# A four-batch SSM block with a quantised ffn on one core: first batch loaded in quarters and normalised by VectorE, parts of the weight preparation and one low part moved between engines, every engine's order written anew

## The edit

- The first batch is loaded in four DMAs of two token tiles in place of two of four, and its statistics wait for quarters. VectorE normalises it with `tensor_scalar` (multiply by rstd1, add nmr1); ScalarE did that. It has a semaphore of its own, `xn0_ready`.
- The row sums of W_out come from four ScalarE copies with an accumulator; a VectorE reduction made them.
- Of the ffn weight chain, the error, the product of tie and step, the mend and the unscaling go from VectorE to GpSimd. The mend is now two subtractions where it was one fused instruction, so that GpSimd has five instructions for VectorE's four.
- The low part of y for batch 0, chunk 3 goes from VectorE to GpSimd.
- All four compute engines have their calls in a new order, and every product gets a new PSUM slot.

```diff
-YLO_DVE = frozenset({(0, 3), (1, 3), (2, 3), (3, 3), (3, 1)})
+YLO_DVE = frozenset({(2, 3), (3, 3), (1, 3), (3, 1)})
@@
-        X_AT = [[5, 3, 0, 5], [5, 3, 3, 0], [0, 2, 0, 2], [5, 3, 5, 3]]
+        X_AT = [[0, 2, 5, 2], [5, 3, 5, 0], [0, 2, 5, 1], [0, 2, 5, 2]]
...                                     (Z_AT, TN_AT, TD_AT, S_AT, CB_AT, OUT_AT, FFN_AT likewise)
@@ SyncE
-            for g in range(2):
-                sp.dma_start(x_of(0)[:, tiles(g), :], x_tiles(0, g * HT, HT)).then_inc(in0_loaded[g], 16)
+            for i in range(4):
+                sp.dma_start(x_of(0)[:, 2 * i:2 * i + 2, :], x_tiles(0, 2 * i, 2)).then_inc(in0_loaded[i], 16)
@@ GpSimd
+            def ffn_error():
+                pool.wait_ge(wstep, 5)
+                ffn_link(pool.tensor_tensor(w_tmp, wq8, w_ffn_nat, ALU.subtract))
+            def ffn_half():
+                pool.wait_ge(wstep, 8)
+                ffn_link(pool.tensor_tensor(w_tmp, w_tmp, w_tmp2, ALU.mult))
+            def ffn_mend():
+                pool.wait_ge(fstep, 2)
+                ffn_link(pool.tensor_tensor(w_ffn_nat, wq8, w_tmp, ALU.subtract))
+                pool.wait_ge(fstep, 3)
+                ffn_link(pool.tensor_tensor(w_tmp, w_ffn_nat, w_tmp, ALU.subtract))
+                pool.wait_ge(fstep, 4)
+                pool.tensor_tensor(blocks(w_tmp), blocks(w_tmp), per_block(w_s64), ALU.mult).then_inc(wd_ready, 1)
@@ GpSimd order, first batch
             prepare_b()
+            centre_w_out()
+            ffn_error()
             w_in_low()
             conv_tap0(0, 0)
+            rstd_1(1, 0)
             dequantise(0, 0)
             conv_tap0(0, 1)
-            rstd_1(1, 0)
             conv_tap0(0, 2)
+            gate(0, 0)
             rstd_1(1, 1)
-            gate(0, 0)
+            ffn_half()
+            gate(0, 1)
+            conv_tap0(0, 3)
+            gate(0, 2)
             make_bias()
-            conv_tap0(0, 3)
-            gate(0, 1)
-            gate(0, 2)
-            centre_w_out()
+            ffn_mend()
             add_bias(0, 0)
+            dequantise(0, 1)
             y_low(0, 0)
             gate(0, 3)
-            w_out_low()
-            dequantise(0, 1)
             y_low(0, 1)
             conv_tap0(1, 0)
             y_low(0, 2)
-            rstd_1(2, 0)
-            add_bias(0, 1)
+            w_out_low()
+            y_low(0, 3)
             conv_tap0(1, 1)
...
@@ ScalarE
+            def w_out_sums():
+                act.wait_ge(w_out_loaded, 16)
+                for c in range(NCH):
+                    act.activation(w_out_f[:, c, :], w_out_f[:, c, :], ACT.Copy,
+                                   accum_out=w_out_sum[:, c:c + 1]).then_inc(w_out_summed, 1)
-            normalise(0, 0)
-            normalise(0, 1)
             xn_high(0, 0)
+            b_exponential()
             xn_high(0, 1)
-            b_exponential()
-            w_in_high()
             mask_b()
+            w_out_sums()
             tap_3(0, 0)
             tap_0(0, 0)
+            w_in_high()
...
@@ TensorE, first batch
             warm(30)
+            t_norm(0, 0)
             warm(26)
-            t_norm(0, 0)
             t_norm(0, 1)
+            x_half(0, 0)
             pe.wait_ge(xn_lo_ready, 1)
...
@@ TensorE, near the end
             pe.wait_ge(taken, 20)
-            pe.wait_ge(tap1_done, 16)
-            z_half(3, 2)
+            z_half(3, 3)
...
-            z_half(3, 3)
-            pe.wait_ge(y_ready, 14)
-            cb_product(3, 2)
...
@@ VectorE
+            def normalise_first(g):
+                dve.wait_ge(nmr1_ready, g + 1)
+                for t in range(g * HT, (g + 1) * HT):
+                    dve.tensor_scalar(xn_of(0)[:, t, :], x_of(0)[:, t, :], rstd1[:, t:t + 1], nmr1[:, t:t + 1],
+                                      ALU.mult, ALU.add).then_inc(xn0_ready, 1)
-            def w_out_sums():
-                dve.wait_ge(w_out_loaded, 16)
-                dve.tensor_reduce(w_out_sum[:, :], w_out_f, AX.X, ALU.add).then_inc(w_out_summed, 1)
-            def ffn_error():
-                link()
-                chain(dve.tensor_tensor(w_tmp, wq8, w_ffn_nat, ALU.subtract))
-            def ffn_tie_step():
-                link()
-                chain(dve.tensor_tensor(w_tmp, w_tmp, w_tmp2, ALU.mult))
-            def ffn_mend():
-                link()
-                chain(dve.scalar_tensor_tensor(w_tmp, w_tmp, -2.0, wq8, ALU.mult, ALU.add))
-            def ffn_unscale():
-                link()
-                dve.tensor_tensor(blocks(w_tmp), blocks(w_tmp), per_block(w_s64), ALU.mult).then_inc(wd_ready, 1)
@@ VectorE order, end of batch 3
             y_product(3, 0)
+            take(2, 5)
+            y_product(3, 1)
             take(2, 6)
-            finish(1, 1)
-            y_product(3, 1)
-            take(2, 7)
+            xd_low(3, 0)
             y_product(3, 2)
+            take(2, 7)
             y_product(3, 3)
             y_low(3, 1)
             y_low(3, 3)
+            finish(1, 1)
             take(3, 0)
```

More of the change, by code:

```diff
@@ L167, in build @@
         sinv = cbank[:, 3 * nbn:4 * nbn]
-        in0_loaded = [sem(f"in0_loaded{i}") for i in range(2)]
+        in0_loaded = [sem(f"in0_loaded{i}") for i in range(4)]
         x_loaded = sem("x_loaded")
@@ L277, in groups, with wait_xn @@
             return LAST_GROUPS if b == LAST else GROUPS
+        def wait_xn(eng, b, n):
+            if b == 0:
+                eng.wait_ge(xn0_ready, n)
+            elif b > 0:
+                eng.wait_ge(xn_ready, NT * (b - 1) + n)
         def scaled_of(b, i):
@@ L514, in _ @@
             gate(1, 0)
+            dequantise(1, 0)
+            rstd_1(2, 0)
+            conv_tap0(1, 3)
             gate(1, 1)
             rstd_1(2, 1)
-            conv_tap0(1, 3)
+            add_bias(0, 1)
             gate(1, 2)
             rstd_2(0, 0)
-            dequantise(1, 0)
             scale_g(0, 0)
             gate(1, 3)
+            dequantise(1, 1)
             add_bias(1, 0)
             y_low(1, 0)
-            dequantise(1, 1)
-            conv_tap0(2, 0)
             y_low(1, 1)
             y_low(1, 2)
+            conv_tap0(2, 0)
             rstd_2(0, 1)
+            scale_g(0, 1)
+            add_bias(1, 1)
             conv_tap0(2, 1)
+            conv_tap0(2, 2)
             gate(2, 0)
-            scale_g(0, 1)
-            conv_tap0(2, 2)
             rstd_1(3, 0)
-            add_bias(1, 1)
+            gate(2, 1)
+            add_bias(2, 0)
             conv_tap0(2, 3)
-            gate(2, 1)
             gate(2, 2)
@@ L540, in _ @@
             dequantise(2, 0)
-            gate(2, 3)
-            add_bias(2, 0)
-            add_bias(2, 1)
             rstd_2(1, 0)
             scale_g(1, 0)
+            add_bias(2, 1)
+            gate(2, 3)
+            y_low(2, 0)
+            add_bias(3, 0)
             dequantise(2, 1)
-            y_low(2, 0)
+            y_low(2, 1)
             conv_tap0(3, 0)
-            y_low(2, 1)
             y_low(2, 2)
             conv_tap0(3, 1)
+            conv_tap0(3, 2)
+            add_bias(3, 1)
             gate(3, 0)
+            conv_tap0(3, 3)
             scale_g(1, 1)
-            conv_tap0(3, 2)
+            gate(3, 1)
             dequantise(3, 0)
-            conv_tap0(3, 3)
-            gate(3, 1)
-            add_bias(3, 0)
+            gate(3, 2)
             rstd_2(1, 1)
-            add_bias(3, 1)
             rstd_2(2, 0)
+            scale_g(2, 0)
+            gate(3, 3)
             dequantise(3, 1)
-            gate(3, 2)
             y_low(3, 0)
-            gate(3, 3)
             y_low(3, 2)
-            scale_g(2, 0)
             scale_g(2, 1)
@@ L769, in _ @@
             tap_0(1, 2)
             tap_3(1, 3)
+            tap_0(1, 3)
             square(0, 0)
-            tap_0(1, 3)
             silu_x(1, 1)
+            xd_high(0, 1)
+            silu_z(1, 1)
+            silu_x(1, 2)
+            normalise(2, 0)
+            silu_x(1, 3)
             square(0, 1)
+            silu_z(1, 2)
+            s_high(1)
+            normalise(2, 1)
             square(0, 2)
-            silu_z(1, 1)
-            normalise(2, 0)
-            silu_x(1, 2)
             square(0, 3)
-            silu_z(1, 2)
@@ L781, in _ @@
-            silu_x(1, 3)
             moments(0, 0)
-            normalise(2, 1)
+            xn_high(2, 0)
             silu_z(1, 3)
[L785 to L788, removed]
             square(0, 4)
             square(0, 5)
+            norm_2(0, 0)
+            xn_high(2, 1)
+            xd_high(1, 0)
             y_high(1, 0)
-            tap_3(2, 0)
-            tap_0(2, 0)
-            xd_high(1, 0)
+            square(0, 6)
+            square(0, 7)
@@ L795, in _ @@
             y_high(1, 1)
             y_high(1, 2)
+            tap_3(2, 0)
+            moments(0, 1)
+            tap_0(2, 0)
             tap_3(2, 1)
-            square(0, 6)
+            y_high(1, 3)
             tap_0(2, 1)
[L800 to L804, removed]
```

(239 more changed lines are left out.)

341 lines of the change are left out of this document (141 added, 200 removed).

## The computation

```python
xn = layernorm(x)                                   # no affine
# mixer on xn
xi, z = split(xn @ W_in.T)                          # 512 + 512 columns
xc = silu(causal_conv4(xi) + conv_b)
h[t] = 0.95 * h[t-1] + xc[t]
y = h * ((xc @ W_x.T)[..., 16:] @ exp(B_log).T) * silu(z)
a = layernorm(xn + y @ W_out.T) * ln_g + ln_b
# ffn on xn: both operands rounded to 6-bit floats with one scale per block of 32
f = mxq(xn) @ mxq(ffn_w).T + ffn_b
out = x + a + f
```

## Where the time went without the edit

| | before |
|---|---|
| median of 3 runs | 227.53 us (226.86 to 228.23) |
| profiled execution, its own time | 225.39 us |
| its span | 223.3 us |
| PE (TensorE) busy | 201.2 us (90%) |
| DVE (VectorE) busy | 198.8 us (89%) |
| POOL (GpSimd) busy | 176.7 us (79%) |
| ACT (ScalarE) busy | 148.4 us (66%) |
| mean granted TensorE clock | 0.993 |

### Profiler output for the unedited kernel

The page is one execution under the profiler, slowest core; times in us unless marked ns, Lnnn a source line. Parts: engine busy times, 40 slices in busy tenths (PEclk is TensorE's granted clock), DMA queues, the critical chain, the costliest instruction groups (busy, mean ns, idle before and its releaser), DMA issues.

```text
span 223.3 us, 3592 instructions
## 1 busy us (share of the span) xinstructions
PE 201.2 (90%) x1276; PEld 168.5 (75%) x1276; DVE 198.8 (89%) x274; ACT 148.4 (66%) x243; POOL 176.7 (79%) x117
## 2 busy tenths in 40 slices
PE   7759679859999999999999999999999999986990
PEld 7648458526699888786689986896889969776990
DVE  2899999999988999798999899789988999877784
ACT  2399679767865688377979852649958754374731
POOL 1406699879999778878799959969999988489493
PEclk9999999999999999999999999999999999999997
DMA  6995100000000000003200220000000002200045
GB/s 209 275 330 167 47 0 0 1 0 3 0 0 4 0 0 0 3 1 99 89 3 1 94 97 0 0 3 0 0 0 3 1 0 97 91 5 0 22 169 188
DMA packets 10809, 11.18 MB, mean 50 GB/s; under 512 B 680, under 2 KB 10152, under 8 KB 10792
## 3 DMA queue, kind: packets, MB, share of 16 engines
q1 hardware_dynamic: 9520, 9.96, 13.7%
q10 hardware_dynamic: 1272, 0.99, 1.6%
HBM read 6.76 MB, written 4.19 MB: 49 GB/s over the span
## 4 chain that ended last, share of the span: by engine, by line
PE 61%; DVE 16%; ACT 7%; issue 6%; POOL 6%; DMA 2%; POOLq 0%; DVEq 0%; ACTq 0%
PE work L896 13%; PE work L897 12%; PE work L898 12%; PE work L987 6%; PE work L992 6%; PE work L988 5%; PE work L892 4%; ACT rows L641 3%; DVE xc L1307 3%; PE work L952 2%; DVE bn L1248 2%; DVE hy_rows L1345 2%; DVE y_lo L1349 2%; DVE xn_lo L1297 2%; POOL xc L384 2%
## 5 line engine op out<-in xcount | busy, mean ns | idle before, releaser
L896 PE MATMUL work<-xn_hi,w_in_lo 128*128 128x512 f32 x128 | 51.4, 402 | 6.3 <-DVE xc L1307 3.4
L897 PE MATMUL work<-xn_lo,w_in_hi 128*128 128x512 f32 x128 | 50.1, 391 | 0.0
L898 PE MATMUL work<-xn_hi,w_in_hi 128*128 128x512 f32 x128 | 49.9, 390 | 0.0
L1307 DVE SCALAR_TENSOR_TENSOR xc<-work,cw,xc 128x1023 f32<-128x1023 f32 (+1 forms) x32 | 40.4, 1271 | 2.4 <-ACT tap L677 2.1
L391 POOL TENSOR_TENSOR hy_rows<-hy_rows,sz 128x1024 f32<-128x1024 f32 x16 | 32.0, 1999 | 8.5 <-ACT sz L684 5.9
L1334 DVE TENSOR_TENSOR_SCAN hy_rows<-cbank,xc 128x1024 f32<-128x1024 f32 x16 | 36.3, 2276 | 0.4 <-ACT xc L688 0.4
L384 POOL TENSOR_TENSOR xc<-xc,tap 128x1021 f32<-128x1021 f32 x16 | 32.6, 2036 | 4.5 <-DVE xc L1307 4.3
L896 PEld LDWEIGHTS work<-xn_hi,w_in_lo 128*128 128x128 f32 x128 | 24.0, 188 | 15.3 <-DVE xc L1307 4.3
L987 PE MATMUL work<-w_out_lo,y_hi 128*128 128x256 f32 x128 | 32.0, 284 | 0.0
L988 PE MATMUL work<-w_out_hi,y_hi 128*128 128x256 f32 x128 | 31.4, 280 | 0.0
L670 ACT ACTIVATE xc<-work,cb,cw 128x1024 f32<-128x1024 f32 x16 | 19.3, 1206 | 13.7 <-PE work L898 13.7
(11 more groups left out here) (94 smaller groups left out, 463.6 us busy)
## 6 DMA issues: line engine op xcount, KB each, us to landing
y<-rows SPq DMA_DIRECT2D x7, 512.0 KB, 2.9
rows<-L_attn_x SPq DMA_DIRECT2D x4, 512.0 KB, 3.6
rows<-L_attn_x SPq DMA_DIRECT2D x2, 1024.0 KB, 10.4
rows<-L_attn_W_in SPq DMA_DIRECT2D x2, 512.0 KB, 9.3
rows<-L_attn_W_out SPq DMA_DIRECT2D x1, 512.0 KB, 12.2
rows<-L_ffn_weight ACTq DMA_DIRECT2D x1, 256.0 KB, 5.7
xc<-L_attn_B_log ACTq DMA_DIRECT2D x1, 256.0 KB
y<-rows SPq DMA_DIRECT2D x1, 256.0 KB, 2.3
```

The lines of the kernel that those rows point to most:

```text
L896: pe.matmul(dst, w_lo, m_hi, start=first, stop=False)
L897: pe.matmul(dst, w_hi, m_lo, start=False, stop=False)
L898: return pe.matmul(dst, w_hi, m_hi, start=False, stop=last)
L1307: dve.scalar_tensor_tensor(xc[:, c, back:], banks(X_AT[b][c])[:, 0:SEQ - back], cw[:, c, k:k + 1], xc[:, c, back:], ALU.mult, ALU.add).the ...
```

## A guess before measuring

TensorE was taken to bound 60 to 194.8 us and VectorE the stage before; gains of 0.7 + 0.2 + 1.7, about 2.6 us off 227.5, gave 224.9 us, range 221.8 to 228.5.

## Measured

The edit cost 0.92% of the run time.

The changed kernel took 229.18 us (median of 10 runs, 226.62 to 230.7), the kernel before 226.81 us (10 runs, 225.92 to 229.91). The ratio is 1.0092, 95% interval 1.0053 to 1.0130: slower by 0.9%, where 1.1% faster was forecast. The profiled execution took 227.3 us with a span of 225.3, against 225.39 and 223.3 before. It is the second shortest of the ten, so the profile shows 2 us of loss, and eight of the other executions were longer, by 1.1 to 3.4 us.

What follows compares the result with a forecast made beforehand.

Steps and rivals of the forecast that it cites:

- The step that failed: Start: quarter loads and earlier normalisation bring first low parts perhaps 0.5 us forward; VectorE's fullness leaves 0.2 us gain.
- The first stage: 15.5 to 60 us, VectorE setting the pace: its work falls by about 1.9 us net, 0.7 us counted.
- One price: First stage: eight normalisations of 256 columns added to VectorE, about 0.21 us each, 1.7 us.
- The end: 194.8 to 209 us: last z projection ahead of batch 2's last four output tiles returns 1.7 of 2.7 us idle.
- The strongest way to the other side: GpSimd's 6.5 us extra delays W_out's low part; TensorE stands some 4 us, 229.3 us; slower by over 0.5%: 0.18.
- TensorE sets the middle of the kernel: 60 to 194.8 us: TensorE idle only 0.9 of 134.8 us, so new orders and PSUM slots can't win much.

Runs made afterwards that it cites:

- all warm-ups ahead: Changed kernel, four DMAs kept, with all 56 warm-up transposes ahead of the first real ones: 228.65 us, ratio 1.0090 to the kernel before.

## Looking back

### Why the prediction was wrong

**The main cause.** The first batch, loaded in four DMAs instead of two, is complete later, and the whole kernel starts later. With two DMAs put back and all else kept, the changed kernel took 225.21 us instead of 229.18, 0.9914 (0.9877 to 0.9951) of the kernel before instead of 1.0092. The four DMAs put alone into the old kernel made it 1.0150 (1.0076 to 1.0224). In the profiles the data of the last tiles ended VectorE's waits at 9.25 to 11.53 us where ScalarE issued its loads as usual, and there was no wait at all at 6.2 to 6.4 us with two.

The median shows twice the loss of the profiles: the profiled execution of the changed kernel took 227.3 us, close to its shortest, and that of the kernel with two DMAs 225.45. The ten executions with four DMAs lie between 226.62 and 230.7 us, the nine with two between 224.13 and 225.45. How late the last quarter landed in the executions without a profile is not known; in the three profiles in which it can be read, of kernels with four DMAs and ScalarE's loads as usual, it was 9.25, 10.04 and 11.53 us.

**The step that failed: the prediction had the quarter loads and the earlier normalisation bring the first low parts of the normalised tokens perhaps 0.5 us forward, and counted 0.2 us of gain for it.** Only the first quarter came sooner, at 3.6 us instead of 4.45. The prediction had no term for when the last one lands. In the changed kernel's VectorE order the first low part stands behind the normalisation of all eight tiles, so the last arrival counts, and that moved the other way by 3 us and more. The sign of this term was wrong, and the loads alone cost 4.0 us by the medians, against a whole forecast gain of 2.6. Nor did the normalisation on VectorE bring anything forward: with two DMAs put back the first projection started at 16.18 us, where it had been 15.58 before.

What delayed the last quarter is settled in part. With ScalarE's loads held until the first quarter had landed it came at 8.3 us instead of 9.25, and the kernel took 1.0033 (1.0008 to 1.0058) of the time before instead of 1.0092. So some of the delay is traffic that the two earlier-issued DMAs had been ahead of: the last of four was issued at 2.2 us, behind ScalarE's from 1.5 us on, the last of two at 1.2. The Trainium skill, "DMA: Bandwidth & Descriptors", section "Issuing engines are not separate DMA queues", says that transfers started by different engines run on the same 16 DMA engines and interleave; the trace agrees, with 0.86 MB of the batch's queue and 0.26 MB of ScalarE's moved between 2 and 6 us, where the old kernel moved 1.10 and 0.22. Why two DMAs of 512 KB finish before others of their queue eat into them, and four of 256 KB do not, stays open.

**The first stage: 0.7 us forecast for VectorE's lighter load, and none seen.** The prediction had VectorE lighter by 1.9 us and counted 0.7 of it. One price was too low: four normalisations on VectorE took 1.35 us where 0.85 was counted, 1.0 us for the eight, and that alone is more than the 0.7. With two DMAs the second four took 2.34 us, with a multiplication on GpSimd from 13.33 to 14.65 us in their middle. GpSimd's steps of 512 columns took 1.1 to 1.3 us where 1.3 was counted.

The stage's order then gave away what TensorE won in idle time. From the first projection to the end of the last matmul (15.58 to 217.5 us before, 16.18 to 217.65 in the changed kernel with two DMAs) TensorE was idle for 10.9 us in the one and 8.2 in the other, 2.7 less, and was busy for 191.0 and 193.2, 2.2 more, for the same matmuls. About half of those 2.2 us are clock. In the kernel with two DMAs TensorE stood for 2.45 us from 37.6 us on, waiting for the silu of z chunk 1, and the profile then shows about 3 us at a granted clock of 0.50, the lower of its two levels of 1.2 and 2.4 GHz; 512-column matmuls took 0.63 us there and 0.39 at full clock. By the tables that wait belongs to the new PSUM slots: z chunk 2 goes where chunk 1 was and has to wait until that is read, where it had followed chunk 0; no run altered the slots. That silu in its turn stood behind GpSimd's first gate, here in the changed kernel:

```profile
38.89 2.00 POOL hy_rows L400
40.98 1.03 ACT sz L725
```

The chain of what ended last runs there almost without a break over GpSimd, from the error of the ffn weight at 24.71 us, 1.11 us that VectorE used to do, to this gate. With two DMAs the gate started at 36.92 us and before the change at 37.14, so the stage was ahead by no more than 0.2 us at that point. No run gave the ffn steps back to VectorE.

Nor is the clock alone to blame: with batch 2's statistics moved behind the second scan the clock stayed at 1.00, 1.1 us of busy time went away, and 1.0 us of idle time came back; the kernel took 225.34 us against 225.21. So what paces this stage is, as far as these runs show, the chain over VectorE, GpSimd and ScalarE with their full loads, and not TensorE's clock or the place of one instruction.

**The end: 1.7 us forecast, 0.8 measured, and the wait behind it was read wrongly.** The prediction read TensorE's wait for the low parts of y as the price of a late last silu, and expected 1.7 of 2.7 us back from moving the last z projection ahead of batch 2's last tiles. The waits for the last silu and y product (0.44 and 0.40 us) did go away. But the wait for the low part of y, which fell from 1.89 to 0.63 us, had another cause, in lines of the kernel before:

```profile
199.17 1.80 DVE L1349 TENSOR_TENSOR y_lo<-hy_rows,y_hi 128x1024 fp32r<-128x1024 f32 x1
199.85 3.37 POOL L432 TENSOR_TENSOR rows<-rows,g_rows 128x1024 f32<-128x1024 f32 x1
200.90 3.40 DVE L1349 TENSOR_TENSOR y_lo<-hy_rows,y_hi 128x1024 fp32r<-128x1024 f32 x1
```

This subtraction usually takes 1.2 us. The second took 3.40 and ended 1.1 us after GpSimd's multiplication had. Had it taken 1.2, it would have ended at about 202.1 us, before TensorE's wait began at 202.46 (an estimate from these rows). So by the profile the 1.89 us were the price of GpSimd's instruction beside it. In the changed kernel one of the two multiplications stands earlier and the other began only at 204.78, and the last low part took 1.21 us; the low part ahead of it took 2.70, beside a subtraction on GpSimd. So the prediction's reason carries 0.84 us of the waits that went away, and GpSimd's instruction moved out of the way carries most of the other 1.26; no run moved the one without the other.

The term was also mis-sized since the new orders opened another wait. The sum of batch 1's second half moved behind the low parts of y, just ahead of an operand that TensorE needs. The timeline of VectorE, GpSimd and TensorE in the changed kernel:

```profile
204.89 3.41 DVE L1414 TENSOR_TENSOR rows<-rows 128x1024 f32<-128x1024 f32 x1
208.22 1.27 DVE L1406 TENSOR_TENSOR rows<-work,rows 128x512 f32<-128x512 f32 x2
209.42 1.21 DVE L1351 TENSOR_TENSOR xd_lo<-work,xd_hi 128x1024 fp32r<-128x1024 f32 x1
```

```profile
204.78 2.44 POOL L441 TENSOR_TENSOR rows<-rows,g_rows 128x1024 f32<-128x1024 f32 x1 [2.03 <-ACT sq_out L747]
```

```profile
210.78 0.35 PE L936 MATMUL work<-w_ffn_hi,xd_lo 128*128 128x256 f32 x1 [1.27 <-DVE xd_lo L1351]
```

The sum takes 3.41 us where the same instruction took 1.21 later in this run, again until 1.1 us after GpSimd's multiplication has ended, and TensorE then waits 1.27 us for the low part of xd. In all, 2.73 us of waits became 1.90.

**The strongest way to the other side named the wrong mechanism.** The prediction's price for a slower kernel had GpSimd late with the low part of W_out, TensorE standing for 4 us before the first output product, and 229.3 us. The number is close to the measured one by luck. TensorE did not stand before the first output product: between 60 and 194.8 us it was not idle at all, 134.80 of 134.80 us, where it had been idle for 0.9 before. GpSimd's six microseconds of new work did not hold up the output product; the first of them stands in the first stage's chain, as said above.

**What held.** TensorE sets the middle of the kernel, and new orders and slots won almost nothing there: 0.9 us at most. Apart from the quarters, the change did make the kernel faster, by 0.9% (0.5% to 1.2%) in one comparison; a kernel that differed from it by two moved calls, and took the same time, came out at 0.3% (0.1% to 0.5%) in another. The profiles of the kernel before and of the changed one with two DMAs have the same span, 223.3 and 223.4 us, so where this gain arises is not shown.

### What to carry to other kernels

When a load is cut into parts so that the work can begin sooner, find out which part the critical chain waits for. If it is the last one, cutting wins nothing, and here it made that one later; look at when the last part lands in the trace, with all the traffic that is issued in the meantime. Holding ScalarE's loads back won a part of it here, and leaving the load in two won all of it. An idle stretch that is taken off one place has to be followed to the end: here one came back as half clock, one as a wait for a tap and one as a wait for another low part. An instruction that takes longer than its like is a wait that no idle time shows; look at what the other engines did beside it before a gain is built on the wait behind it. And a matching total proves no mechanism: check the wait that it was built on.

### What the runs showed of the hardware

- The same 1 MB, as four DMAs of 256 KB instead of two of 512 KB on one queue, was waited for until 9.25, 10.04 and 11.53 us of the span in three kernels, and was there by 6.2 to 6.4 in those with two, with other loads behind and beside it. Issuing took 1.97 us instead of 0.99. With ScalarE's loads held back the last quarter ended a wait at 8.32 us, though 1.05 MB had gone through the queue by 6 us.
- TensorE's clock: after an idle time of 1.87 us ahead of the first real transposes (the kernel before) and one of 2.05 us up to 39.75 us (two DMAs, statistics moved) it was at 1.00. One of 2.05 us ahead of the first real transposes (two DMAs alone) and those of 2.42 to 2.47 us ahead of the third z projection went with about 3 us at 0.50, where matmuls of 512 columns took 0.63 us instead of 0.39. So the same idle time was seen with either level. After 4.46 us (the old kernel with four DMAs) and after 3.53 and 2.48 us close together (all warm-ups ahead) the stretch at 0.50 was about 10 us long, and the first projections lay in it.
- An addition on VectorE with both inputs in SBUF, 1024 columns, started 0.1 us after GpSimd's multiplication of the same size, took 3.41 us instead of 1.21, and ended 1.1 us after GpSimd's had. The Trainium skill, "SBUF — State Buffer", section "Who interferes with whom", says that such a VectorE operation and GpSimd's reads exclude each other, and whoever comes second waits for the whole instruction of the other; the trace agrees, 2.33 us of wait and 1.08 of work. The subtraction on VectorE in the kernel before shows the same, 2.32 us and 1.08 beside a GpSimd multiplication that started 1.05 us ahead of it.
